# A GNN and mixture-of-experts kernel on one core: the linear attention's output product is computed between the groups of the graph stage, and its sum is added from DRAM in the graph attention

## The diff under test

The linear attention's products leave the attention stage. The graph stage computes them, three products after each of four groups in every twelve, into psM; ScalarE copies each tile's sum to a buffer, and it goes to DRAM. The splits of q and M into high and low parts are made in the projections and stored. The attention loads each tile's sum, GpSimd adds it to X, and the Wo product of a tile is issued one tile late, with buffers of its own for the transposed heads. The graph stage's loops are written out in full; VectorE makes the float16 rows of every fourth group, not of every second one; the adjacency's zeroing is shared by three engines; and the wait for the adjacency's store is moved to the end of the attention. In TensorE's attention, turned, values, heads and outputs are the steps of the old back(t): the transposes of the probabilities, the product with v, the transposes of the heads, and the 12 Wo products.

```diff
@@ build_graph
-    UNROLL = 2 * BATCH
+    STEP = NG // NT
+    PIECES = (2, 4, 6, 8)
...
         def _(sp):
...
-            loop(sp, n_batches, load, head=2, done_steps=2)
-            sp.wait_ge(S.adj_added, group_done(NG - 1) + BASE)
-            sp.dma_start(G.adj_dram, adj[:, :]).then_inc(S.adj_out, 16)
+            per_tile = STEP // BATCH
+            for m in range(2, n_batches):
+                load(m)
+                if m % per_tile == 1 and m > per_tile:
+                    store_mix(m // per_tile - 1)
+                if m % (2 * per_tile) == 0 and m:
+                    load_queries(m // (2 * per_tile))
+            through(sp, NG - 1)
+            sp.wait_ge(S.adj_added, NG + BASE)
+            sp.dma_start(G.adj_dram, adj[:, :]).then_inc(G.adj_out, 16)
+            store_mix(NT - 1)
             sp.wait_ge(S.weights_in, 16 * W.loads + BASE)
-            sp.wait_ge(S.adj_out, 16 + BASE)
+            sp.wait_ge(S.mix_out, 16 * NT + BASE)
...
         def _(act):
...
-                if k % 2:
-                    act.activation(row16[:, k % RING], far[:, k % 2], ACT.Relu, scale=-1.0, bias=1.0
-                                   ).then_inc(S.row16_odd, 2)
+                if g % 4:
+                    act.activation(row16[:, g % RING], far[:, g % 2], ACT.Relu, scale=-1.0, bias=1.0
+                                   ).then_inc(S.row16_act, 1)
...
+                t = g // STEP
+                if g % STEP == PIECES[-1] + 1:
+                    act.wait_ge(S.mix_done, t + 1 + BASE)
+                    act.wait_ge(S.mix_out, 16 * t + BASE)
+                    act.activation(mix[:, :], psM[t % 2][:, :], ACT.Copy).then_inc(S.mix_ready, 1)
+            act.activation(number16[:, :], G.iota512[:, :], ACT.Copy).then_inc(S.numbered, 1)
+            rest = words[:, dve_part + pool_part:].bitcast(F32)
+            act.activation(rest, G.iota512[:, 0:1].to_broadcast(rest.shape), ACT.Copy, scale=0.0).then_inc(S.adj_zero, 1)
...
         def _(dve):
-            dve.tensor_copy(number16[:, :], G.iota512[:, :]).then_inc(S.numbered, 1)
-            dve.memset(adj[:, 0:half].bitcast(U32), 0).then_inc(S.adj_zero, 1)
+            dve.memset(words[:, 0:dve_part], 0).then_inc(S.adj_zero, 1)
...
-                    if k % 2 == 0:
+                    if g % 4 == 0:
                         dve.tensor_scalar(row16[:, n, i], number16[:, 0:P], rec[:, u, c + i, 8:9], None,
...
         def _(pe):
...
+            def mixed(t, c):
...
+                for i, (a, m) in enumerate(((mqh, Mh), (mqh, Ml), (mql, Mh))):
+                    mm = pe.matmul(psM[j][:, :], a[:, c, n], m[:, c], start=(c + i == 0), stop=(c == DC - 1 and i == 2))
...
                 mm.then_inc(S.g_done, 1)
-            loop(pe, NG, body, UNROLL)
+                if g % STEP in PIECES:
+                    mixed(g // STEP, PIECES.index(g % STEP))
...
@@ graph_attention
         def _(sp):
+            def load_mix(t):
+                if t:
+                    sp.wait_ge(S.x_biased, t + BASE)
+                else:
+                    sp.wait_ge(S.bsum_ready, 1 + BASE)
+                sp.dma_start(mix[:, :], G.mix_dram[:, t * D:(t + 1) * D]).then_inc(S.mix_in, 16)
             W.load_block(sp, G, 1, 1, S.in1)
...
+            sp.wait_ge(G.adj_out, 16)
...
             for t in range(NT):
-                pool.tensor_tensor(G.X[:, t], G.X[:, t], W.bsum[:, :], ALU.add).then_inc(S.x_biased, 1)
+                pool.tensor_tensor(G.X[:, t], G.X[:, t], W.bsum[:, :], ALU.add).then_inc(S.x_summed, 1)
+                pool.wait_ge(S.mix_in, 16 * (t + 1) + BASE)
+                pool.wait_ge(S.x_summed, t + 1 + BASE)
+                pool.tensor_tensor(G.X[:, t], G.X[:, t], mix[:, :], ALU.add).then_inc(S.x_biased, 1)
...
         def _(pe):
...
-                linear(0)
...
-                linear(1)
-                linear(2)
...
-                linear(3)
...
             scores(0)
             for t in range(NT):
+                turned(t)
                 if t + 1 < NT:
                     scores(t + 1)
-                back(t)
+                values(t)
+                if t:
+                    outputs(t - 1)
+                heads(t)
+            outputs(NT - 1)
...
@@ attention_projections
...
+                    for dst, part in ((G.qh_dram, qh), (G.ql_dram, ql)):
+                        sp.dma_start(dst.rearrange("p (k c n) -> p k c n", c=DC, n=BLK)[:, 2 * n:2 * n + 2, c],
+                                     part[:, s % 2].bitcast(F32).rearrange("p (k n) -> p k n", k=2)
+                                     ).then_inc(q_out[s % 2], 16)
...
+                dve.tensor_tensor(ql[:, s % 2], G.Q[:, s % DC, s // DC * D:(s // DC + 1) * D], qh[:, s % 2],
+                                  ALU.subtract).then_inc(S.q_lo, 1)
...
+                act.activation(qh[:, s % 2], G.Q[:, s % DC, s // DC * D:(s // DC + 1) * D], ACT.Copy
+                               ).then_inc(S.q_hi, 1)
```

More of the change, by code:

```diff
@@ L637, in __init__, with sb @@
     def __init__(self, nc, ctx):
-        def sb(name, shape):
-            return ctx.enter_context(nc.sbuf_tensor(f"attn_{name}", shape, F32))
+        def sb(name, shape, dt=F32):
+            return ctx.enter_context(nc.sbuf_tensor(f"attn_{name}", shape, dt))
         self.wo = sb("wo", [P, DC, D])
-        self.M = sb("M", [P, PAIRS, D])
         self.bo, self.bsum = (sb(n, [P, D]) for n in ("bo", "bsum"))
-        self.q, self.k, self.mq = ([sb(n, [P, DC, BLK])] for n in ("q0", "k0", "mq0"))
+        self.q, self.k = ([sb(n, [P, DC, BLK])] for n in ("q0", "k0"))
         self.v = [sb("v0", [P, 2, HEADS, VW])]
-        self.loads = 8
+        self.loads = 6
     def load_block(self, eng, G, b, u, sem):
         n = slice(b * DC * BLK, (b + 1) * DC * BLK)
-        for dst, source in ((self.q, G.aq_dram), (self.k, G.ak_dram), (self.mq, G.q_dram)):
+        for dst, source in ((self.q, G.aq_dram), (self.k, G.ak_dram)):
             eng.dma_start(dst[u][:, :, :].rearrange("p c n -> p (c n)"), source[:, n]).then_inc(sem, 16)
@@ L686, in build_graph @@
         sums = ph.sb("sums", [P, 2, BCOLS])
+        Mh, Ml = (ph.sb(n, [P, PAIRS, D], F32R) for n in ("Mh", "Ml"))
+        mqh, mql = (ph.sb(n, [P, DC, BLK], F32R) for n in ("mqh", "mql"))
+        mix = ph.sb("mix", [P, D])
         psA = [ph.ps(f"psA{u}", [P, ACOLS]) for u in range(RING)]
         psB = [ph.ps(f"psB{u}", [P, D]) for u in range(2)]
+        psM = [ph.ps(f"psM{u}", [P, D]) for u in range(2)]
         names = ("rec_in0 rec_in1 bias_zero adj_zero numbered hot_ready bucket_ready far_ready row_ready "
-                 "row16_even row16_odd cols_ready bias_ready g_done adj_added sums_out bias_added adj_out "
-                 "weights_in passed passed_dve").split()
+                 "row16_dve row16_act cols_ready bias_ready g_done adj_added sums_out bias_added weights_in "
+                 "m_in mq_in mix_done mix_ready mix_out").split()
         S = type("Sems", (), dict(zip(names, ph.sems(*names))))
@@ L694, in build_graph @@
         block = ph.block()
[L695 to L707, removed]
-            for g in range(AHEAD):
-                make(g, g)
-            loop(eng, NG, body, UNROLL, peel=UNROLL)
+        words = adj[:, :].bitcast(U32)
@@ new lines, in build_graph, with through, batch_in, ahead @@
+        dve_part, pool_part = 8192, 2048
+        def through(eng, g):
+            if g >= 0:
+                eng.wait_ge(S.g_done, g + 1 + BASE)
+        def batch_in(eng, g):
+            if g % BATCH == 0:
+                m = g // BATCH
+                eng.wait_ge(rec_in[m % 2], 16 * (m // 2 + 1) + BASE)
+        def ahead(make, finish):
+            for g in range(AHEAD):
+                make(g)
+            for g in range(NG):
+                if g + AHEAD < NG:
+                    make(g + AHEAD)
+                finish(g)
@@ new lines, in load_queries, with store_mix @@
+            def load_queries(b):
+                if b:
+                    sp.wait_ge(S.mix_done, 2 * b + BASE)
+                n = slice(b * DC * BLK, (b + 1) * DC * BLK)
+                for dst, source in ((mqh, G.qh_dram), (mql, G.ql_dram)):
+                    sp.dma_start(dst[:, :, :].bitcast(F32).rearrange("p c n -> p (c n)"), source[:, n]
+                                 ).then_inc(S.mq_in, 16)
+            def store_mix(t):
+                sp.wait_ge(S.mix_ready, t + 1 + BASE)
+                sp.dma_start(G.mix_dram[:, t * D:(t + 1) * D], mix[:, :]).then_inc(S.mix_out, 16)
@@ L739, in _, with weigh @@
             pool.wait_ge(S.bias_zero, 1 + BASE)
[L741 to L746, removed]
+            def weigh(g):
+                u, c, n = g // BATCH % 2, 2 * (g % BATCH), g % RING
+                if g % BATCH == 0:
+                    pool.wait_ge(S.hot_ready, g // BATCH + 1 + BASE)
+                through(pool, g - RING)
@@ L755, in add @@
                 a = G.BIAS[:, bass.ds(b * BCOLS, BCOLS)]
[L757 to L760, removed]
+                if g:
```

(161 more changed lines are left out.)

177 lines of the change are left out of this document (97 added, 80 removed).

## The computation

```python
xn = _layernorm(x, axis=-1)
x = x + _L0_gnn_ref(xn, ...) + _L0_mix_ref(xn[None], ...)[0]
# _L0_gnn_ref: softmax attention within graphs of 64 nodes, with an edge bias
attn = attn.at[b_idx, loc_src, loc_dst].add(edge_attr @ We + be)
out = jnp.einsum('bnmh,bmhd->bnhd', softmax(attn), v) @ Wo + bo
# _L0_mix_ref: linear attention over all tokens
context = jnp.einsum('bhnd,bhne->bhde', k, v)
denom = jnp.einsum('bhnd,bhd->bhn', q, k.sum(2))[..., None] + 1e-08
out = (jnp.einsum('bhnd,bhde->bhne', q, context) / denom) @ w_out.T + b_out
# the second layer needs, for each node, the mean over its neighbours:
summed = jax.ops.segment_sum(x[src], dst, num_segments=x.shape[0])
```

## Baseline

| what | us |
|---|---|
| median of 3 runs | 2775.19 (2770.97 to 2776.02) |
| profiled execution, its own time | 2769.89 |
| span of its profile | 2768.1 |
| first and last product into graph_psA start at | 467.5 and 796.0 |
| first and last instruction on attn_psY start at | 832.0 and 988.6 |
| 550 to 600 us (graph stage): busy PE, DVE, ACT, POOL | 30.20, 50.00, 39.66, 31.65 of 50 |
| 850 to 900 us (attention): busy PE, DVE, ACT | 50.00, 31.02, 17.24 of 50 |
| attention's loads of 0.5 MB (q, k, mq, v, issued one after the other): median time to landing | 3.8, 4.7, 5.5, 6.8 |
| wait of TensorE for the head outputs before the Wo product, all 16 tiles | 6.8 |

### One profiled run, no edit

How to read it: one execution, slowest core, us unless ns; L and a number is a source line. 1 busy time by engine, 2 the same in 40 slices (tenths; PEclk the granted TensorE clock), 3 DMA queues, 4 the chain that set the end, 5 groups by cost and what they waited for, 6 DMA issues and landing times. The chain is left out here.

```text
span 2768.1 us, 44830 instructions
## 1 busy us (share of the span) xinstructions
PE 2267.2 (82%) x14214; PEld 1878.4 (68%) x14219; DVE 1672.9 (60%) x2962; ACT 1105.1 (40%) x2379; POOL 997.9 (36%) x1108
## 2 busy tenths in 40 slices
PE   5797994556749963999999959899898978697885
PEld 4697883444528843999999947688797566486771
DVE  6544575999966625666666638567311477545775
ACT  3222212777843323666666622211222322424550
POOL 0677776666642002222333314000000055304655
PEclk9899997999879996999999989999799989899995
DMA  7211553000032212322425224111210010213646
GB/s 237 80 51 51 174 187 123 7 7 7 7 155 93 93 62 92 137 82 86 148 57 209 88 88 137 47 52 38 73 31 8 16 61 24 100 31 99 195 139 190
DMA packets 103619, 246.45 MB, mean 89 GB/s; under 512 B 36105, under 2 KB 40969, under 8 KB 100817
## 3 DMA queue, kind: packets, MB, share of 16 engines
q1 hardware_dynamic: 66000, 152.21, 15.8%
q0 software_dynamic: 37232, 90.62, 10.7%
q10 hardware_dynamic: 272, 2.10, 0.2%
HBM read 243.87 MB, written 79.63 MB: 117 GB/s over the span
## 5 line engine op out<-in xcount | busy, mean ns | idle before, releaser
L2889 POOL DMA_INDIRECT rec_dram<-rec,rec_place x256 | 273.1, 1067 | 88.5 <-issue 82.5
L838 PE MATMUL graph_psA<-graph_cols,graph_row 128*128 128x512 f16 x384 | 126.6, 414 | 145.5 <-DVE graph_row L811 120.1
L1933 PE MATMUL expertsA__psH<-expertsA__xh,expertsA__w1h 128*128 128x256 f32 x736 | 208.5, 283 | 9.5 <-DVE expertsA__w1l L1873 7.1
L1933 PE MATMUL expertsA__psH<-expertsA__xh,expertsA__w1l 128*128 128x256 f32 x736 | 207.6, 282 | 0.0
L1933 PE MATMUL expertsA__psH<-expertsA__xl,expertsA__w1h 128*128 128x256 f32 x736 | 207.4, 282 | 0.0
L808 DVE TENSOR_SCALAR graph_cols<-graph_number,graph_rec 128x512 f16<-128x512 f16 x384 | 179.4, 487 | 0.0
L1945 PE MATMUL expertsA__psY<-expertsA__w2h,expertsA__hh 128*128 128x512 f32 x368 | 147.9, 402 | 5.9 <-issue 5.9
L843 PEld LDWEIGHTS graph_psB<-graph_bias,graph_row 128*128 128x128 f32 x768 | 127.0, 209 | 33.8 <-issue 9.1
L747 POOL TENSOR_TENSOR graph_bias<-graph_hot,graph_rec 128x256 f32<-128x256 f16 x192 | 120.0, 625 | 81.4 <-DVE graph_hot L804 68.3
L1933 PEld LDWEIGHTS expertsA__psH<-expertsA__xh,expertsA__w1h 128*128 128x128 f32 x736 | 140.4, 191 | 11.1 <-issue 7.3
L838 PEld LDWEIGHTS graph_psA<-graph_cols,graph_row 128*128 128x128 f16 x384 | 25.8, 103 | 177.5 <-issue 175.9
(11 more groups left out here) (654 smaller groups left out, 7120.8 us busy)
## 6 DMA issues: line engine op xcount, KB each, us to landing
ys_dram<-expertsA__y SPq DMA_DIRECT2D x23, 512.0 KB, 2.8
ys_dram<-expertsB__y SPq DMA_DIRECT2D x23, 512.0 KB, 2.9
nmean_adj<-adj_dram SPq DMA_DIRECT2D x16, 512.0 KB, 3.7
av_dram<-aproj_av SPq DMA_DIRECT2D x8, 528.0 KB, 3.1
attn_v<-av_dram SPq DMA_DIRECT2D x8, 528.0 KB, 6.8
sort_owner<-key_dram SPq DMA_DIRECT2D x2, 2048.0 KB, 17.7
X<-in_x SPq DMA_DIRECT2D x1, 4096.0 KB, 33.5
rec_dram<-rec,rec_place POOLq DMA_INDIRECT x256
```

What stands on the lines that cost most here:

```text
L838: pe.matmul(psA[n][:, :], row16[:, n, i], cols[:, n, i], start=(i == 0), stop=(i == 1))
L1933: mm = pe.matmul(psH[(u * FC + f) % RING][:, 0:BLK], a[:, c, n], b[:, c], start=(c + k == 0), stop=(c == DC - 1 and k == 2))
L2889: pool.indirect_dma_start(out=G.rec_dram, out_offset=bass.IndirectOffsetOnAxis(ap=G.rec_place[:, j:j + 1], axis=0), in_=G.rec[:, j], in_of ...
```

## Expected

The prediction took VectorE to bound the graph stage, a lone DMA the gap behind it and TensorE the attention; -46 - 18 - 8 + 1 + 2 = -69 gave 2706 us, range 2674 to 2738.

## On the chip

Faster: a run takes 1.8% less time than it did.

The changed kernel takes 2724.89 us (median of 4 runs, 2720.59 to 2725.56), beside 2775.61 us of the kernel before (now of 4 runs): a ratio of 0.9818, with a 95% interval of 0.9801 to 0.9835, or 51 us less. The span of its profile is 2722.3 us.

A forecast was written before the change was run, and what follows sets the result against it.

The forecast's parts named there:

- the 192 products: Attention: the linear attention's products leave TensorE there, at about 0.25 us each, 48 us in all.
- 6.8 us of waits: Attention: TensorE's waits for the head outputs, which the Wo product issued one tile late can fill.
- a slower clock and a new start: Attention: a slower clock and a new fill stand against the savings, leaving 46 us off; not sized separately.
- they need not lengthen the graph stage: Graph stage: the moved products find TensorE 60% busy, 30.20 of 50 us, so they need add no time.
- the strongest way to a loss: Graph stage: products hold up the four-buffer ring; a group takes 2.1, not 1.73 us, 71 us more; 2795 us in all.
- 18 us off: Graph stage: VectorE hands ScalarE 96 instructions of 0.24 us, 23 us; ScalarE then nearly fills, so 18 counted.
- The stage's start: Graph stage's start: VectorE loses its 7.2 us cast and the zeroing is split three ways, 8 us off.
- the wait stays: Graph stage's end: the last tile's store, behind the adjacency's on one queue, is waited for; 0 gained, 1 us more.
- The other case of the forecast: Graph stage's end: the queue lets the small store pass the adjacency's; 23 us more go, 2683 us in all.
- 2 us for the splits and stores: Projections: splits and stores run beside a long chain of scatters, 2 us lost.
- the graph stage's two terms: Graph stage: 18 us off for rows handed to ScalarE, 8 us off at its start.

## Looking back

### Why the prediction was right, and in which step it was not

**The main cause.** Of the 51 us, 43 come from the attention, which TensorE bounds: 192 products less are its work there, and the Wo product of the tile before keeps it from waiting. From its first score product to its last residual the stage took 166.9 us before and takes 124.1 now. Two parts of the change act on it, and only both together pay, as four kernels show:

| attention, us | Wo product in its own tile | Wo product one tile late |
|---|---|---|
| with the 12 further products in each tile | 166.9 (the kernel before) | 165.4 (12 products of the same shape put back) |
| without them | 189.5 (the late product undone) | 124.1 (the changed kernel) |

The kernel before also splits q and M within the stage, which the other three do not; so 1.5 us is what the late order and the missing splits are worth together while the products stay.

The forecast priced the 192 products at 0.25 us each, 48 us in all, added 6.8 us of waits that the late Wo product fills, and took about 9 us back for a slower clock and a new start, for which it gave no working: 46 us. Its mechanism was right, but the near match with 43 is in part luck, because the terms were off in ways that cancel. The products are worth 0.23 us each or 44 us: with 12 put back a tile takes 9.36 us and not 6.59. The filling of waits was worth 1.5 us at most while the products stayed.

Against the 9 us stand, as far as the runs show, 3.6. TensorE's granted clock stood at 0.50 for the first 24.7 us of the attention; in the kernel before, with the 12 products put back, and with four buffers for the split q it rose after 17 to 18 us. The first residual came 25.4 us after the first load, and 21.7 with the four buffers, whose attention has the same instructions. The changed kernel, then the one with four buffers:

```profile
837.00:838.00 1.00, 1.00 (x4) 0.71 (x4) 0.00 (x0) 0.00 (x0) 0.00 (x0) 0.50 1.07 427
838.00:839.00 1.00, 1.00 (x8) 0.86 (x7) 0.31 (x1) 0.00 (x0) 0.00 (x0) 0.96 0.99 397
```

```profile
815.00:816.00 1.00, 1.00 (x25) 0.67 (x26) 0.12 (x1) 0.74 (x2) 0.00 (x0) 0.50 0.16 59
816.00:817.00 1.00, 1.00 (x25) 0.89 (x21) 0.40 (x1) 0.10 (x1) 0.96 (x1) 0.80 0.00 0
```

Seeing the late Wo product only as a filler for 6.8 us was too small a view: the 12 products also covered the waits for VectorE's division and ScalarE's copy. With the products gone and the Wo product left in its own tile, TensorE waited 2.3 us in every tile, its mean granted clock was 0.77 to 0.83 and not 1.00, and the kernel took 2794 us, 22 more than before. So the work taken away would have made the kernel slower without the reorder.

With the late product undone no single wait in the running tiles was over 1.7 us. The Trainium skill, in "TensorE: Matmul & The Clock Gate", section "A second HAM failure mode: psum-queue depth-cycling", describes another kernel in which TensorE idled briefly but often between groups of matmuls, and its clock swung between half and full rate. The kernel with the late product undone agrees, with 0.50 in the 5 us of its Wo products at 875 us and 0.99 in the 5 us behind them.

**The products moved for nothing.** The forecast said that they need not lengthen the graph stage, because VectorE bounds it and TensorE was 60% busy. Right: with 11 of 12 left out the stage took 313.7 us, with all of them 315.3. What it named as the strongest way to a loss, products that hold up the ring of four buffers and 2.1 us a group, did not come: a group takes 315.3 / 192 = 1.64 us.

**The lighter VectorE.** The forecast took 18 us off for 96 instructions of 0.24 us given to ScalarE; the stage lost 17. With these rows given back to VectorE it took 331.8 us, against 332.3 before. So that step was right in its cause. It came to 18 by another way than the stage did: it took 23 us of VectorE's time and left 5 off because ScalarE nearly fills. ScalarE is busy 46 of 50 us, as it had said, but VectorE is still busy 50.00 of 50, and an instruction was worth 0.17 to 0.18 us and not 0.24; no run shows ScalarE holding the stage back. The stage's start gained 7 us, 8 forecast; no run undid that part alone.

**The adjacency's store.** The forecast said that the wait stays, because the last tile's sum is stored behind the adjacency on the same queue and the stage waits for that sum. Right: that store of 0.25 MB landed 21.0 us after its issue (the median of the 16 such stores is 2.1), and the attention began 24.4 us after the adjacency's store, 23.6 before. The other case of the forecast, a small store that passes the large one and 2683 us, did not come.

```profile
DMA to landing us min/median/max: 2.1/2.1/21.0
```

With the small store issued first, the attention began 3.3 us after the store, and 10.5 us were gained. Not all 20 were kept, since the second block's loads then stood behind the 4 MB and TensorE waited 8.7 us for them. The Trainium skill, "DMA: Bandwidth & Descriptors", section "Queues, rings and completion order", says that each DMA engine consumes a ring's descriptors in ring order. Both runs agree, with the 21.0 us of the small store and the 8.7 us of the loads.

**The step that was mis-sized: the projections.** The forecast allowed 2 us for the splits and stores put there; they cost 15. It counted the splits and stores beside the chain of scatters, and that work does fit. What it missed is a ring of two buffers for the split q: SyncE issues, in program order, the store that frees a buffer behind the store of v, which waits for VectorE, and behind the next loads of x. ScalarE stood up to 19.8 us, 86.9 us in six waits, for a free buffer; meanwhile it does not evict the next block's products, and a block took 28 us, not 19.5. With four buffers and the same work a block took 19.5 us, the stage ended where it had ended before, and the kernel took 2706.08 us. That is 19 us less than the changed kernel, of which 15 are the buffers'. The rest is the attention's start, 21.7 and not 25.4 us to the first residual, where the clock rose earlier; the kernel with 11 of the 12 products left out of the graph stage, which has the changed kernel's projections and attention, shows the same 21.7 us, so that part is not the buffers'.

With that term at 15 instead of 2, the attention at 43 instead of 46, and the graph stage's two terms at 17 and 7 instead of 18 and 8, the forecast of 2706 becomes 2724, and 2724.89 was measured. The chances were bolder than the forecast's own range: 0.93 stood on "faster" and 0.03 on "same", while everything from 2720 us up in that range is less than 2% off and counts as the same, as the measured 1.8% does.

### What to carry to other kernels

When work is taken out of the busiest engine's stream, ask which waits it was covering: here the removal alone made the attention 23 us longer, and with a later, independent product put into the gap it gained 43. A store moved off the critical path stays on it as long as anything issued behind it on the same queue is waited for. And count the buffers of any new staging step against the slowest wait ahead of the store that frees them, not against its work alone.

### What the runs showed of the hardware

- A low granted clock of TensorE cost the graph stage nothing, because VectorE bounds it. In the kernel before the clock was 1.00 from 550 to 600 us and 0.87 from 700 to 750 us; TensorE's busy time rose with that from 30.20 to 35.91 of 50 us, and VectorE ran 130 and 135 instructions. With the products between the groups the clock was 0.97 to 1.00, and with the old division of the rows the stage had the length of before (331.8 and 332.3 us). What made the clock fall in the kernel before is not shown.

```profile
550.00:600.00 50.00, 30.20 (x174) 20.49 (x174) 50.00 (x130) 39.66 (x131) 31.65 (x60) 1.00 0.03 8
...
700.00:750.00 50.00, 35.91 (x179) 25.41 (x179) 50.00 (x135) 40.37 (x134) 31.32 (x59) 0.87 0.04 8
```

- In the attention, the same products of a tile ran at a mean clock of 1.00 where TensorE had almost no gap, and at 0.77 to 0.83 with two waits in each tile, of at most 1.7 and 0.7 us. What is left of the longer tile beside the waits (2.1 us a tile) is about as much as the waits themselves (2.3 us).
- The clock's rise at the start of the attention came about 17 us after the first load with four buffers for the split q and 24.7 us after it in the changed kernel, with the same instructions in the stage; it moved the first residual by 3.6 us.
- A cast of 512 elements took VectorE 7.17 us beside GpSimd's memset of 6.93 us; after the change VectorE's memset began at 466.46, where GpSimd's memset of 1.80 us, begun at 464.68, ended. No run took the two apart.
